# Where the inputs are transposed, when the projections run, and a loop written out in a fused GNN kernel

## The diff under test

Each load of x and adj for the projections becomes four loads that place 32x32 blocks: block (m, n) of the source goes to block (n, m) of the tile, in rows of 128 bytes. VectorE then transposes each 32x32 block in place of TensorE's two products and ScalarE's two copies, x at unit 6 and adj two steps later in the same unit. The projections move from unit 11 to unit 9 on TensorE and VectorE. The loop goes: all 66 slots are written out on every engine, with constants for t.

```diff
-    PEEL, LOOP_END, BODY = 12, B - 2, 10
...
-            for t in range(PEEL):
-                slot(t, t // 2, t % 2, True, True, t >= 1, t >= 2, min(t, 4), t * QUARTS % YRING)
-            with engine.Fori(0, (LOOP_END - PEEL) // BODY) as turn:
-                for s in range(PEEL, PEEL + BODY):
-                    slot(turn * BODY + s, turn * (BODY // 2) + s // 2, s % 2, True, True, True, True, 4, s * QUARTS % YRING)
-            for t in range(LOOP_END, B + 2):
-                slot(t, t // 2, t % 2, t < B, t + 1 < B, t <= B, True, 4, t * QUARTS % YRING)
+            for t in range(B + 2):
+                slot(t, t // 2, t % 2, t < B, t + 1 < B, 1 <= t <= B, t >= 2, min(t, 4), t * QUARTS % YRING)
...
+            def load_blocks(dst, src, sem):
+                for n in range(GROUPS):
+                    rows = slice(n * GROUP, (n + 1) * GROUP)
+                    sp.dma_start(dst[rows].rearrange("r (m c) -> r m c", c=GROUP),
+                                 src[:, rows].rearrange("(m r) c -> r m c", r=GROUP)).then_inc(sem, 16)
...
-                    sp.wait_ge(xT_ps_s, t + 1)
-                    sp.dma_start(x_in[:, p, :], x[bass.ds(t + 2, 1)].rearrange("o s h -> (o s) h")).then_inc(x_loaded[p], 16)
-                    sp.wait_ge(adjT_ps_s, t + 1)
-                    sp.dma_start(adj_in[:, p, :], adj[bass.ds(t + 2, 1)].rearrange("o s h -> (o s) h")).then_inc(adj_loaded[p], 16)
+                    sp.wait_ge(xT_sb_s, t + 1)
+                    load_blocks(x_in[:, p, :], x[bass.ds(t + 2, 1)].rearrange("o s h -> (o s) h"), x_loaded[p])
+                    sp.wait_ge(adjT_sb_s, t + 1)
+                    load_blocks(adj_in[:, p, :], adj[bass.ds(t + 2, 1)].rearrange("o s h -> (o s) h"), adj_loaded[p])
...
-                    if prep and u == 9:
-                        prep_copies(t + 1, early + 1)
-                        copy(adjT[:, 1 - p, :], prep_ps[:, 1, :]).then_inc(adjT_sb_s, 1)
...
+            def transpose_x(b, p, loads, later):
+                dve.wait_ge(x_loaded[p], loads)
+                if later:
+                    dve.wait_ge(ab_ps_s, b)
+                nc.vector.transpose(xT[:], x_in[:, p, :]).then_inc(xT_sb_s, 1)
+            def transpose_adj(b, p, loads, later):
+                dve.wait_ge(adj_loaded[p], loads)
+                if later:
+                    dve.wait_ge(w_ready, b - 1)
+                    dve.wait_ge(adjS_ready, b - 1)
+                nc.vector.transpose(adjT[:, p, :], adj_in[:, p, :]).then_inc(adjT_sb_s, 1)
...
-                    if prep and (u, e) == (11, 0):
+                    if prep and (u, e) == (6, 0):
+                        transpose_x(t + 1, 1 - p, nth16(half, p, 1) * GROUPS, True)
+                    if prep and (u, e) == (6, 2):
+                        transpose_adj(t + 1, 1 - p, nth16(half, p, 1) * GROUPS, early >= 1)
+                    if prep and (u, e) == (9, 0):
...
-                mm(prep_ps[:, 0, :], x_in[:, p, :], ident[:]).then_inc(xT_ps_s, 1)
-                pe.wait_ge(adj_loaded[p], loads)
-                mm(prep_ps[:, 1, :], adj_in[:, p, :], ident[:]).then_inc(adjT_ps_s, 1)
...
-                    if prep and u == 7:
+                    if prep and u == 9:
                         if tail:
                             pe.wait_ge(x1p_ready, t - 1)
-                        prep_transposes(t + 1, 1 - p, nth16(half, p, 1), True)
-                    if prep and u == 11:
-                        prep_products(t + 1)
+                        prep_products(t + 1, True)
```

More of the change, by code:

```diff
@@ L136, in gnn_pair_kernel @@
             [sem(f"{n}_{p}") for p in range(2)] for n in ("x_loaded", "adj_loaded", "xres_loaded", "out_stored"))
-        xT_ps_s, adjT_ps_s, adjT_sb_s = sem("xT_in_psum"), sem("adjT_in_psum"), sem("adjT_in_sbuf")
+        xT_sb_s, adjT_sb_s = sem("xT_in_sbuf"), sem("adjT_in_sbuf")
         ab_ps_s, ab_sb_s = sem("ab_in_psum"), sem("ab_in_sbuf")
@@ L171, in _ @@
         def _(sp):
+            def load_blocks(dst, src, sem):
[3 more added lines that the diff above has]
+                                 src[:, rows].rearrange("(m r) c -> r m c", r=GROUP)).then_inc(sem, 16)
             for b in range(2):
-                sp.dma_start(x_in[:, b, :], x[b]).then_inc(x_loaded[b], 16)
-                sp.dma_start(adj_in[:, b, :], adj[b]).then_inc(adj_loaded[b], 16)
+                load_blocks(x_in[:, b, :], x[b], x_loaded[b])
+                load_blocks(adj_in[:, b, :], adj[b], adj_loaded[b])
                 if b == 0:
@@ L271, in copy @@
                 return nc.scalar.activation(dst, src, ACT.Copy)
[L273 to L284, removed]
             def relu(t, u):
@@ L301, in _ @@
             nc.scalar.preload_act_table_set("natural_log_exp_and_others")
-            prep_copies(0, 0)
-            copy(adjT[:, 0, :], prep_ps[:, 1, :]).then_inc(adjT_sb_s, 1)
             for u in range(2):
@@ L388, in _ @@
             nc.vector.memset(x1e[:], 1.0).then_inc(s_setup_dve, 1)
+            transpose_x(0, 0, 16 * GROUPS, False)
+            transpose_adj(0, 0, 16 * GROUPS, False)
             dve.wait_ge(s_const, 6)
@@ L536, in mm, with prep_products @@
                 return last
-            def prep_transposes(b, p, loads, later):
-                pe.wait_ge(x_loaded[p], loads)
+            def prep_products(b, later):
+                pe.wait_ge(xT_sb_s, b + 1)
                 if later:
                     pe.wait_ge(ab_sb_s, b)
-                mm(prep_ps[:, 0, :], x_in[:, p, :], ident[:]).then_inc(xT_ps_s, 1)
-                pe.wait_ge(adj_loaded[p], loads)
-                mm(prep_ps[:, 1, :], adj_in[:, p, :], ident[:]).then_inc(adjT_ps_s, 1)
-            def prep_products(b):
-                pe.wait_ge(adjT_sb_s, b + 1)
                 mm(prep_ps[:, 2, :], w1a[:], xT[:])
@@ L554, in _ @@
             pe.wait_ge(s_const, 6)
-            prep_transposes(0, 0, 16, False)
             pe.wait_ge(s_w, 16 * 9)
@@ L564, in _ @@
             pe.wait_ge(s_w1, 16 * 3)
-            prep_products(0)
+            prep_products(0, False)
             pe.wait_ge(s_setup_dve, 14)
```

## The program it belongs to

```python
hi = x @ W1[:H]; hj = x @ W1[H:]                       # (b, s, k)
h = relu(hi[:, :, None, :] + hj[:, None, :, :] + b1)   # all pairs (b, i, j, k)
y = layernorm(h @ W2 + b2, gamma, beta)
out = einsum('bij,bijh->bih', adj, y)
x = layernorm(x + out)
# second layer: attention
Wh = x @ W_w.T + W_b
e = exp(Wh @ a_w[:C] [:, :, None] + Wh @ a_w[C:] [:, None, :] + a_b) * adj
x = layernorm(x + (e / e.sum(2)) @ x)
```

## The kernel as it stood

| what | us |
|---|---|
| median of three runs | 2393.05 |
| the profiled execution, its own time | 2389.61 |
| its span | 2387.6 |
| TensorE matmul busy | 2349.4 (98%) |
| ScalarE busy | 2200.3 (92%) |
| VectorE busy | 2108.2 (88%) |
| GpSimd busy | 2015.2 (84%) |
| chain that ended last | TensorE 96%, ScalarE 2%, VectorE 1%, issue 1% |

### Its profile

One profiled execution on the slowest core, in us unless ns is written; L12 is line 12 of the kernel. 1 busy time (PEld: TensorE's weight loads), 2 busy tenths in 40 slices (PEclk: granted clock), 3 DMA queues, 4 the chain that ended last, 5 costly groups with the idle time before them and its releaser, 6 DMA issues.

```text
span 2387.6 us, 179792 instructions
## 1 busy us (share of the span) xinstructions
PE 2349.4 (98%) x73280; PEld 2118.9 (89%) x73280; DVE 2108.2 (88%) x17881; ACT 2200.3 (92%) x3841; POOL 2015.2 (84%) x1227
## 2 busy tenths in 40 slices
PE   8999999999999999999999999999999999999997
PEld 7888888899898899889889889989999889999996
DVE  7898998888898888888889899888898888888897
ACT  7999999999999899999899999989999989999996
POOL 8888888888888888888788888888888878888884
PEclk9999999999999999999999999999999999999999
DMA  0000000000000000000000000000000000000000
GB/s 20 10 15 16 10 16 16 11 16 16 11 16 10 17 16 10 16 12 15 17 11 16 14 12 16 11 17 16 11 16 12 15 17 10 16 16 10 16 9 11
DMA packets 48651, 33.06 MB, mean 14 GB/s; under 512 B 6208, under 2 KB 47808, under 8 KB 47808
## 3 DMA queue, kind: packets, MB, share of 16 engines
q1 hardware_dynamic: 46512, 21.12, 3.2%
q10 hardware_dynamic: 1296, 0.20, 0.0%
HBM read 17.11 MB, written 4.19 MB: 9 GB/s over the span
## 4 chain that ended last, share of the span: by engine, by line
PE 96%; ACT 2%; DVE 1%; issue 1%; POOL 0%; ACTq 0%; DMA 0%; DVEq 0%
PE y_ps L535 74%; PE agg_ps L580 18%; PE prep_ps L535 4%; ACT y L271 1%; ACT h L289 1%; PE att_ps L535 1%; DVE squares L521 0%; POOL h L260 0%; DMA beta_rows<-in_L_gnn_beta_dram 0%; DVE o_sb L454 0%; DVE q L521 0%; POOL wz L251 0%; ACT x1s L354 0%; DVE x1e L472 0%; DVE att_ps L498 0%
## 5 line engine op out<-in xcount | busy, mean ns | idle before, releaser
L260 POOL TENSOR_TENSOR h<-bT,aT 128x1024 f32<-128x1024 f32 x1024 | 1942.4, 1916 | 319.2 <-PE y_ps L535 303.6
L521 DVE CUSTOM_DVE_ANT_0 squares<-y_ps,y 128x128 bf16<-128x128 f32 x8192 | 1848.8, 285 | 219.9 <-ACT y L271 199.2
L535 PEld LDWEIGHTS y_ps<-w_pair,h 128*32 128x32 f32 x65536 | 1894.0, 110 | 160.3 <-issue 108.0
L535 PE MATMUL y_ps<-w_pair,h 128*32 128x128 f32 x65536 | 1961.6, 273 | 17.1 <-issue 11.5
L271 ACT ACTIVATE y<-y_ps 128x508 f32<-128x508 f32 x2048 | 1142.8, 598 | 138.0 <-PE y_ps L535 130.6
L289 ACT ACTIVATE h<-h 128x1024 f32<-128x1024 f32 x1024 | 1092.0, 1066 | 18.3 <-POOL h L260 15.9
L521 DVE DVE_READ_ACCUMULATOR2_ANT q<- 128x1 f32 x8192 | 678.6, 83 | 0.0
L580 PE MATMUL agg_ps<-y,wz 128*32 128x512 f32 x4096 | 583.8, 592 | 0.0
L580 PEld LDWEIGHTS agg_ps<-y,wz 128*32 128x32 f32 x4096 | 173.6, 110 | 3.4 <-issue 3.0
L454 DVE SCALAR_TENSOR_TENSOR o_sb<-agg_ps,part,o_sb 128x128 f32<-128x128 f32 x192 | 66.5, 347 | 0.2
L234 POOL TENSOR_TENSOR wz<-adjT,rstd 128x128 f32<-128x128 f32 x64 | 34.4, 538 | 33.4 <-ACT rstd L323 33.4
(11 more groups left out here) (89 smaller groups left out, 709.9 us busy)
## 6 DMA issues: line engine op xcount, KB each, us to landing
x_in<-in_x_dram SPq DMA_DIRECT2D x64, 64.0 KB, 2.6
adj_in<-in_adj_dram SPq DMA_DIRECT2D x64, 64.0 KB, 2.6
x_res<-in_x_dram SPq DMA_DIRECT2D x64, 64.0 KB, 2.1
adj_res<-in_adj_dram SPq DMA_DIRECT2D x64, 64.0 KB, 2.0
out_dram<-x_out SPq DMA_DIRECT2D x64, 64.0 KB, 1.8
w<-in_L_gnn_W_dram ACTq DMA_DIRECT2D x1, 64.0 KB, 2.4
w1a<-in_L_gnn_W_dram SPq DMA_DIRECT2D x1, 64.0 KB, 2.2
w1b<-in_L_gnn_W_dram SPq DMA_DIRECT2D x1, 64.0 KB, 2.3
```

The lines of the kernel that those rows point to most:

```text
L260: nc.gpsimd.tensor_tensor(h[:, u % HRING].rearrange("k (r g) s -> k r g s", g=GROUPS), bT[:, p, :].unsqueeze(1).unsqueeze(1).broadcast_to( ...
L521: last = nc.vector.tensor_tensor_reduce(out=squares[:, (first_bank + k) % YRING, n, :], in0=y_ps[(first_bank + k) % YRING][:, n, :], in1=y ...
L535: last = nc.tensor.matmul(dst[cols], lhsT[:, cols], rhs, start=True, stop=True, tile_position=(0, g * GROUP))
```

## Forecast, written ahead of the run

The prediction took TensorE, its matmuls busy for 98% of the span, to bound the kernel. It summed 2393 - 28 (products) - 19 (ends of turns) + 4 (waits and start) = 2350 us, range 2338 to 2367 us.

## Measured

The edit saved 2.2% of the run time.

The changed kernel takes 2337.26 us (median of 4 runs, 2335.85 to 2340.04), beside 2392.1 us for the kernel before on the same chip: a ratio of 0.9779, with a 95% interval of 0.9763 to 0.9795. The profiled execution took 2335.85 us, with a span of 2333.9 us in place of 2387.6.

What follows compares the result with a forecast made beforehand.

Steps and rivals of the forecast that it cites:

- TensorE bounds the kernel, so what leaves it shortens the slot: Whole kernel: TensorE's matmuls are busy 98% of the span, and each chain step inside a 36.34 us slot is a matmul.
- The products are worth 28 us: Every slot on TensorE: two identity products, 16 matmul records, go; 0.44 us per slot, 64 times, saves 28 us.
- Ends of turns cost 4.3 us each, four or five of them, so the loop is worth 17 to 21 us: Between loop turns: unit 3 products lie 40.66 us apart instead of 36.34; written-out code has no ends, saving 17 to 21 us.
- Waits for free PSUM banks and a later start, +4 us: VectorE's extra work in units 5 and 7: 0 to 10 us of waits; more loads at the start: 1 to 3 us.
- Projections at unit 9 instead of 11 are worth nothing: Projections moved from unit 11 to 9: takes no work off TensorE, so worth nothing by itself.
- The rival: 128-byte pieces hold up the fetch of TensorE's code: Each slot's 1024 load pieces delay instruction fetch 1.7 us, adding 107 us, near 2455 us; little weight, slower overall 0.05.

## Looking back

### Why the prediction was right in its mechanism, and which of its terms were off

The kernel went from 2392.1 to 2337.26 us (ratio 0.9779, interval 0.9763 to 0.9795). The main cause is two savings on TensorE, of about equal size. First, 16 matmul records a slot went. Written-out slots shrank from 36.34 to 35.91 us, and 0.43 x 64 = 27.5 us. Second, the loop went. The 50 slots inside it took 1845.0 us where written-out slots take 1817.0, so it cost 28.0 us. Writing the slots out with nothing else changed gave 2364.26 us, 26.8 less than before. With the transposes on VectorE but the loop kept, the kernel took 2370.22 us, 20.8 less. Each part brings a gain alone, but the second is smaller beside a loop: the four ends of turns cost 17.6 us before and 28.4 us in that kernel. The prediction took the parts to be independent.

- *TensorE bounds the kernel, so what leaves it shortens the slot.* Right. It put out 11324 matmuls in 360 us in written-out slots before, and 11324 after.
- *The products are worth 28 us.* Right in written-out code: 27.5 us. The Trainium skill, page "VectorE: DVE Perf Modes", section "The three transpose paths", says that VectorE transposes 32x32 blocks only. That is why the loads place the blocks; no run here shows the rule by a time.
- *Ends of turns cost 4.3 us each, four or five of them, so the loop is worth 17 to 21 us.* Here the sum was off, and this is the term of the sum that was mis-sized: 19 us assumed, 28.0 us measured. The price of an end was right, four at 4.4 us and the leaving of the loop at nothing, 17.6 us, though it was read as one jump in time and not taken apart. What I left out is that the other slots of the loop were longer too, 36.6 us on average in place of 36.34, or 10.4 us over 42 slots. I had measured one slot that happened to be undisturbed and took it for all.
- *Waits for free PSUM banks and a later start, +4 us.* This was also off; both are nothing. A transpose takes 0.31 us (estimate: 0.35). VectorE's busy time in 360 us rose from 323.7 to 329.5 us in written-out slots and still left room. TensorE's waits for VectorE's q fell from 2.7 us to none, and 2.2 us of them had been a stop at the end of a turn. VectorE's row sum of slot 2 started at 88.6 us, and at 89.0 before. The first transpose, at 4.54 us, is done long before the first projection at 10.5 us, which came at 10.4 before, behind the setup of the weights.
- *Projections at unit 9 instead of 11 are worth nothing.* Right: put back to 11, the kernel took 2339.19 us, within the uncertainty.
- *The rival: 128-byte pieces hold up the fetch of TensorE's code.* It did not happen in written-out code. TensorE's idle time with no releaser is 0.3 us in all, and with whole loads the kernel took 2335.83 us, the same within the uncertainty. The packets took less than the 26 ns assumed: 4.3% of 16 spans of 2333.9 us over 101808 packets is 15.8 ns each, a mean over all packets of the queue.

With both terms corrected the sum is 2393 - 28 - 28 = 2337 us, which was measured. The predicted time of 2350 us was 13 us too high, 9 of them from the loop and 4 from costs that did not come. The range began at 2338 us. The median of 2337.26 us fell just below it; counted as the ratio of 0.9779 from the 2393 us of the forecast it is 2340 us, just inside.

Why does a jump back cost so much? At the second end of a turn TensorE idled 2.4 us, ScalarE 2.4 us and VectorE 2.0 us, and nothing in the profile released them. In written-out code no such idle time exists. The queue that carries TensorE's code (1024 fewer matmuls and weight loads took 0.13 MB off it) moved 9.67 MB with the loop and 9.45 MB without, so the loop's code was fetched again in each turn. It moves pieces of 16 KB. At the second end a piece landed at 1186.3 us, and TensorE went on at 1187.9. In that way every one of TensorE's 16 stops of over 0.05 us between slot 12 and slot 62 ended 1.2 to 1.8 us behind the landing of such a piece. So did all 16 in the changed kernel with its loop, though pieces come only once in about 4 us. The Trainium skill, page "Runtime: NRT & Kernel Launch", section "Instruction fetch mechanics", says that a taken branch whose target lies outside the current window of code forces a fetch of the target before the engine can go on, and names this as one reason why kernels prefer to be unrolled. This case's traces agree, with those idle times and landings beside it. With one jump in place of four (two turns of 20 slots) the changed kernel took 2348.88 us, beside 2370.22 us with four.

TensorE's own stops are 9.4 of the 17.6 us at the four ends. Most of the rest is its clock. Behind three of the four stops the granted clock fell from 1.00 to 0.50 (1.2 GHz in place of 2.4) for 3.4 us, after TensorE had stood idle for 2.2 to 2.4 us. There 192 pair products took 7.11 us, beside 5.87 us behind the first stop, where the clock stayed at 1.00. At half speed three times 3.4 us lose 5.1 us, an estimate from these stretches. A stop alone does not decide it: with one jump TensorE stopped for 2.26 and 1.54 us and the clock did not fall. Short further stops near the first end are 1.0 us more, and 2.1 us are not taken apart. GpSimd stood idle for up to 4.4 us before its next h at an end, but no wait of TensorE for h or for a free bank followed in the trace, so I do not count that as a cost.

The clock and a second stop also say why the loop was dearer in the changed kernel, 28.4 us for four ends. First stops are 10.4 of them, second stops 7.2, and the low clock 9.4 (estimate), as it lasted 6.8 us at three of the ends. The second stops come 40 matmuls behind the first. They are not the loads' doing, as they stay with whole loads. At the second end the next piece of code was on its way from 1174.3 to 1175.8 us, and TensorE, which had stopped at 1175.1, went on at 1177.0. At all four ends it went on 1.2 to 1.5 us behind the landing of that piece. So by the traces it waited for its code a second time; no run moved the code to test this.

One thing stays open. The other slots of the loop were 10.4 us longer before (6.8 and 5.0 us in two loops of the changed kernel). Short stops of up to 0.5 us, each behind a late piece of code as above, are 3.5 us of the 10.4. The rest shows no idle time. TensorE's program has 2315 operations on registers with the loop and none without, but whether they are the rest, or make the pieces late, was not isolated.

### What to carry to other kernels

When an engine issues tens of thousands of instructions and bounds the kernel, price a loop by the whole stretch inside it, divided by its slots, against written-out slots in the same trace, and not only by the gap at the jump. The gap showed 4.4 us an end; the stretch showed 28 us, 10 more than the gaps. Look at the granted clock behind each stop as well: a stop of 2.4 us of TensorE here cost another 1.7 us (estimate) after it had ended, at three ends of four. Work on a saturated TensorE that another engine with spare time can do in 0.3 us is worth moving even when the loads become finer. Here they were issued a slot ahead; closer loads were not tried.

### What the runs showed of the hardware

- A jump back is not one stop but one on several engines: 2.2 to 2.7 us on TensorE over all loops, 1.9 to 2.2 us on VectorE and 2.0 to 2.5 us on ScalarE, whose stop is put down to GpSimd's h at nine of thirteen ends. TensorE can stop a second time 40 or 52 matmuls later (0.8 to 2.2 us), in the changed kernels; in the one before it was 0.1 us at one end and nothing at the others.
- TensorE's stops in a loop end 1.2 to 1.8 us after a 16 KB piece of its code has landed, in all four kernels with a loop.
- TensorE's granted clock can fall to 0.50 around such a stop: 3.4 us each at three of four ends before, 6.8, 6.8, 6.8 and 3.4 us in the changed kernel with the same loop, and not at all with one jump.
- Leaving a loop cost nothing: 36.4 and 36.3 us for the slots around it.
- The same loop cost 28.0 us before and 35.2 us in the changed kernel (29.0 with whole loads), against slots written out.
- VectorE's transpose of 128x128 float32 from SBUF takes 0.31 us:
```profile
L368 DVE STREAM_TRANSPOSE xT<-x_in 128x128 f32<-128x128 f32 x64 | 19.6, 307 | 3.1 <-DMA x_in<-in_x_dram 3.1
L377 DVE STREAM_TRANSPOSE adjT<-adj_in 128x128 f32<-128x128 f32 x64 | 19.6, 306 | 1.3 <-DMA adj_in<-in_adj_dram 1.3
```
This is VectorE's list of groups of the kernel after. Its idle times before them, 3.1 and 1.3 us once each, are the first slot's waits for the loads; no later transpose waited.
